# Layer 2 of a four-layer kernel in the memory's 128 channels, with a new bank limit and a later position table

## The chip, the cores and the metric

The kernel runs on one core of a Trainium2 chip. The metric is the device time of one execution in microseconds (us); the time of a kernel is the median of several executions. A profiled execution adds a trace of every instruction on the five engines: PE (TensorE, its weight loads listed as PEld), DVE (VectorE), ACT (ScalarE), POOL (GpSimd) and SP (SyncE, which here only issues transfers).

## The reference, cut to what matters

Four batches of 256 tokens x 256 channels pass four layers. Layers 0 and 3 are cross-attention blocks with 16 heads and a feed-forward part; layer 1 is self-attention, cross-attention and a gated feed-forward part. Layer 2, which the change rewrites, reads a memory of 256 rows x 128 channels per batch:

```
memory_proj = einsum('bme,de->bmd', memory, W_mem)                 # W_mem: 256 x 128
scores = einsum('bnd,bmd->bnm', hidden, memory_proj) / sqrt(256)
attn = softmax(scores)
memory_context = einsum('bnm,bmd->bnd', attn, memory_proj)
gate = sigmoid(concat([hidden, memory_context]) @ W_gate.T + b_gate)   # W_gate: 256 x 512
fused = hidden + gate * memory_context
return rmsnorm(fused, norm_w)
```

The memory is the context `ctx_1024`, which the other layers read too.

## The kernel before, in words

All arithmetic is in 32-bit floats. Two batches are in flight at a time (two slots), so that the four batches make two rounds. One batch's work in one phase is cut into steps such as `("qproj", 4, b, i)`; phases 0 and 4 are the 16-head attentions of layers 0 and 3 (called x), 1 and 2 the self- and cross-attention of layer 1, 5 its feed-forward part, 3 is layer 2, and 6 and 10 the feed-forward parts of layers 0 and 3.

The order of the steps on each engine is not written by hand. `schedule()` makes it on the host, before the kernel is built: a greedy planner with a table of costs (`WORK`), a list of what each step needs (`needs`), and earliest times for the start of the program (`FIRST`, `SECOND`). `streams` gives the order of steps inside one batch. The planner also deals out the eight PSUM banks: a matrix step takes a bank that is free, and `holder` says which later step gives it back. The scores of heads may be issued only while few banks are held by heads whose drain is not yet planned:

```python
if kind == "scores" and sum(1 for h, g in zip(holder, gone) if g is None and h[0][0] in ("scores", "probs", "flipped")) + TOGETHER[what] > HELD:
    continue
```

`TOGETHER` is 2 heads at a time in the x phases and 4 in self and cross; `HELD` is 4. Each engine then runs its own list in order, and semaphores per bank (`filled`, `drained`) carry the dependencies. SP walks the list of matrix steps and issues a load when a named step has filled its bank.

Layer 2 before, for each batch (a product is one 128 x 128 by 128 x 256 matrix product, which stands in the trace as two MATMUL records; a transpose of 128 x 128 is one record):

- `mem` 0 and 1: the memory projected to 256 channels in two layouts, `kmem` and `vmem`, 2 products each, copied out by ACT.
- `hT`: the stream transposed (4 transposes). `mscores`: 4 products; DVE takes the row maximum, ACT the exponential with its sums.
- `mprobsT`: 4 transposes. `mvalues`: 4 products; DVE divides by the sums while it takes the result, `mctx`, out of the bank.
- `mctxT`: 4 transposes of `mctx`, so that the gate can read it. `mgate`: 8 products (4 with the stream, 4 with `mctx`); DVE adds the bias, ACT applies the sigmoid.
- `fuse` and `fused`: DVE multiplies, adds to the stream and normalizes.

At the start, SP issues the loads of context, identity, stream, gains, masks, gates, positions, `iota` and rotary rows in that order; ACT and POOL issue the weights. DVE turns the masks into floats (`masks`), builds the one-hot position table (`pos`, lines 1395 to 1402), and computes the first normalization (`stats`, `norm`) that PE's first `hT` waits for. In DVE's list, `pos` stands between the masks of batch 0 and those of batch 1. The context lies in the buffer of `h` until it is transposed, so the context of the next round is loaded when `hT` of phase 10 has read `h`.

## Time and profile before

| what | before |
|---|---|
| three timed runs | 1003.84, 1008.38, 1010.39 us; median 1008.38 us |
| profiled execution, its own time | 1003.44 us |
| its span, first to last instruction | 1001.6 us (1.8 us lie around it) |
| mean granted TensorE clock | 0.959 of 2.4 GHz |
| busy: PE, PEld | 916.5 us (92%), 677.2 us (68%) |
| busy: DVE, ACT, POOL | 509.2 us (51%), 428.0 us (43%), 38.9 us (4%) |
| chain that ended last | PE 82%, DVE 9%, issue 3%, ACT 3%, DMA 2% |

Busy shares are means over stages with different limits; PE's busy time comes from modelled ends, so the spacing of matrix instructions is read from their starts or from the chain. "Issue" in the chain is time in which an engine waited for nothing that the profile shows. A granted clock of 1.00 is 2.4 GHz and 0.50 is 1.2 GHz; a value between is a mix of the two over time.

### The profile page before, as it was taken

How to read it: one execution, taken by the hardware profiler on the slowest of the kernel's cores; microseconds unless marked ns; L12 is line 12 of the kernel's file. 1: busy time of each engine (PE TensorE's matmuls, PEld its weight loads, DVE VectorE, ACT ScalarE, POOL GpSimd, SP SyncE). 2: the span in 40 equal slices, each digit the busy share in tenths (PEclk: the TensorE clock that was granted, in tenths of full speed). 3: DMA queues.
4: the chain of work that ended last, by engine and by line, in shares of the span. 5: the costliest groups of instructions: out<-in, count | busy, mean ns of one | idle time of the engine just before them, and what ended most of it. 6: DMA issues, size and time to landing. Idle time of an engine off the chain costs nothing.

```text
span 1001.6 us, 16738 instructions
## 1 busy us (share of the span) xinstructions
PE 916.5 (92%) x6224; PEld 677.2 (68%) x6224; DVE 509.2 (51%) x1872; ACT 428.0 (43%) x1074; POOL 38.9 (4%) x60
## 2 busy tenths in 40 slices
PE   1799989977899999999998899998888999999997
PEld 1577767555567878777776678755554778776776
DVE  0577733665454224848322993455454433377741
ACT  1575713233332236848227862232333403375841
POOL 3001010000000000000000001000000000000000
PEclk9899999997879999999999999989886999999999
DMA  9200210400000002002232001040000000200000
GB/s 320 91 1 1 85 43 1 170 3 1 1 1 1 1 1 84 1 19 79 73 108 84 1 1 44 1 170 2 1 1 2 1 1 1 84 1 1 1 1 22
DMA packets 23247, 37.69 MB, mean 38 GB/s; under 512 B 2400, under 2 KB 17328, under 8 KB 23168
## 3 DMA queue, kind: packets, MB, share of 16 engines
q1 hardware_dynamic: 20656, 29.97, 8.9%
q0 software_dynamic: 912, 3.51, 0.9%
q10 hardware_dynamic: 1600, 3.15, 0.9%
q8 instruction: 51, 0.84, 0.3%
q14 instruction: 28, 0.23, 0.1%
HBM read 35.57 MB, written 1.05 MB: 37 GB/s over the span
## 4 chain that ended last, share of the span: by engine, by line
PE 82%; DVE 9%; issue 3%; ACT 3%; DMA 2%; SPq 1%; POOL 0%; DVEq 0%; ACTq 0%
PE bank L1001 31%; PE bank L1015 18%; PE bank L906 8%; PE bank L990 6%; PE bank L978 5%; PE bank L951 5%; PE bank L1024 4%; PE bank L930 4%; DMA iota<-const_iota 2%; DVE masked L1459 1%; DVE probs L1477 1%; DVE h L1492 1%; PE bank L940 1%; DVE unread L1459 1%; DVE qc_tmp L1437 1%
## 5 line engine op out<-in xcount | busy, mean ns | idle before, releaser
L1276 ACT ACTIVATE probs<-masked,negmax 128x256 f32<-128x256 f32 x256 | 127.0, 498 | 33.6 <-DVE negmax L1459 20.4
L1459 DVE CUSTOM_DVE_ANT_0 masked<-bank,media 128x256 f32<-128x256 f32 x256 | 95.7, 420 | 63.8 <-PE bank L906 32.4
L1001 PE MATMUL bank<-hT,w_gu 128*128 128x256 f32 (+1 forms) x384 | 87.5, 382 | 0.0
L1477 DVE TENSOR_SCALAR probs<-probs,rsum 128x256 f32<-128x256 f32 x256 | 81.9, 362 | 4.6
L1001 PEld LDWEIGHTS bank<-hT,w_gu 128*128 128x128 f32 (+1 forms) x384 | 67.0, 179 | 17.6 <-issue 5.0
L951 PE MATMUL bank<-ident,probs 128*128 128x128 f32 x512 | 70.1, 278 | 8.5 <-DVE probs L1477 8.3
L951 PEld LDWEIGHTS bank<-ident,probs 128*128 128x128 f32 x512 | 57.1, 141 | 27.3 <-issue 24.8
L1294 ACT ACTIVATE probsT<-bank 128x512 f32<-128x512 f32 (+1 forms) x128 | 59.7, 555 | 32.7 <-PE bank L930 18.1
L906 PE MATMUL bank<-kT,qT 64*128 64x256 f32 x512 | 69.2, 400 | 0.0
L1001 PE MATMUL bank<-hT,w_q 128*128 128x256 f32 x256 | 61.0, 383 | 2.2 <-ACT hT L1216 2.2
L978 PE MATMUL bank<-probsT,v 128*64 128x256 f32 x512 | 61.7, 385 | 1.4 <-DVE probsT L1469 1.2
L1001 PE MATMUL bank<-hT,w 128*128 128x256 f32 x256 | 59.5, 382 | 2.5 <-ACT hT L1216 2.5
L1437 DVE TENSOR_REDUCE qc_tmp<-bank 128x2 f32<-128x512 f32 x64 | 39.7, 684 | 42.6 <-PE bank L906 42.6
L1015 PE MATMUL bank<-w,g_act 128*128 128x256 f32 x256 | 59.0, 382 | 1.6 <-ACT g_act L1239 1.6
L1015 PE MATMUL bank<-w_o,qT 128*128 128x256 f32 x256 | 56.9, 380 | 2.3 <-DVE qT L1485 2.3
L1001 PEld LDWEIGHTS bank<-hT,w_q 128*128 128x128 f32 x256 | 47.7, 190 | 15.9 <-issue 7.8
L906 PEld LDWEIGHTS bank<-kT,qT 64*128 64x128 f32 x512 | 46.0, 188 | 15.6 <-issue 11.2
L1015 PEld LDWEIGHTS bank<-w_o,qT 128*128 128x128 f32 x256 | 48.3, 190 | 11.0 <-issue 3.8
L1001 PEld LDWEIGHTS bank<-hT,w 128*128 128x128 f32 x256 | 47.1, 190 | 11.0 <-ACT hT L1216 3.2
L1015 PEld LDWEIGHTS bank<-w,g_act 128*128 128x128 f32 x256 | 47.5, 190 | 10.3 <-issue 4.5
L1508 DVE SCALAR_TENSOR_TENSOR x<-bank,gates,x 128x512 f32<-128x512 f32 x16 | 12.0, 750 | 81.9 <-PE bank L1015 81.9
L1328 POOL TENSOR_TENSOR rstd<-ms,half 128x2 f32<-128x2 f32 x32 | 22.2, 693 | 773.4 <-DVE ms L1366 563.9
(159 smaller groups left out, 1420.8 us busy)
## 6 DMA issues: line engine op xcount, KB each, us to landing
w<-L_W SPq DMA_DIRECT2D x8, 1024.0 KB, 7.6
w_kv<-L_Wkv SPq DMA_DIRECT2D x6, 512.0 KB, 4.6
w_q<-L_Wq SPq DMA_DIRECT2D x3, 1024.0 KB, 7.5
w_o<-L_Wo SPq DMA_DIRECT2D x3, 1024.0 KB, 5.6
w_gu<-L_v_gate SPq DMA_DIRECT2D x2, 688.0 KB, 4.5
w_gu<-L_l_gate SPq DMA_DIRECT2D x2, 688.0 KB, 5.8
w_gu<-L_v_up SPq DMA_DIRECT2D x2, 688.0 KB, 7.5
w_gu<-L_l_up SPq DMA_DIRECT2D x2, 688.0 KB, 8.9
```

Of the source, the lines that this page charges most:

```text
L906: last = mm(bank_of(key)[:, t * T:t * T + n], q[r:r + rows, j, tok(t)], k[r:r + rows, j, 0:n], start=True, stop=True, tile_position=(r, 0))
L930: last = mm(bank_of(key)[:, t * T:t * T + T - q0], k[r:r + rows, j, tok(t)], q[r:r + rows, j, q0:T], start=(phase == 2 or t == 0), stop=(p ...
L951: last = tr(bank_of(key)[:, at:at + P], probs[:, m % PROBS, t, k * P:(k + 1) * P], ident[:, :])
L978: last = mm(O[XD * (a % 2):XD * (a % 2) + XD, T * (a // 2):T * (a // 2) + T], v[s][:, k, hd * XD:(hd + 1) * XD], pt[:, k * T:(k + 1) * T], ...
L990: last = mm(O[32 * a:32 * a + 32, at + q0:at + T], columns, pt[:, k * T:k * T + T - q0], start=opens and k == 0 and at == 0, stop=closes a ...
L1001: last = mm(bank_of(key)[0:rows, cols], stationary, moving, start=(n == 0), stop=(n == len(terms) - 1))
L1015: last = mm(bank_of(key)[:, wide(t)], tiles[:, tok(t)], weights, start=(n == 0), stop=(n == len(terms) - 1))
L1276: last = nc.scalar.activation(probs[:, m % PROBS, t, :], masked[:, m % MASKED, t, :], ACT.Exp, bias=negmax[:, m % SMALL, t:t + 1], scale=-1.0,
L1294: nc.scalar.activation(probsT[:, n % PTS, 0:cols], src[:, 0:cols], ACT.Exp, scale=sign).then_inc(free, 1)
L1437: nc.vector.tensor_reduce(qc_tmp[s][:, :, i // 4, i % 4, CD], bank_of(step)[:, :].rearrange("p (t k) -> p t k", t=TT), AX_X, ALU.max, nega ...
L1459: last = nc.vector.tensor_tensor_reduce(out=less, in0=bank_of(step)[:, t * T:t * T + cols], in1=mask, scale=1.0, scalar=BIG, op0=ALU.add, ...
L1477: last = ts(p_t, p_t, rsum[:, m % SMALL, t:t + 1], None, ALU.mult)
```

## The change

It rewrites layer 2 so that the work with the memory stays in its 128 channels. Once per program, `memw` transposes `W_mem` back to 256 x 128 (2 transposes) and `gmem` multiplies it with the memory's half of the gate weight (2 products) into `w_gmem`. For each batch:

- `mem` and its two layouts are gone. `mq` projects the stream to the 128 channels (2 products, ACT copies it out with the scale).
- `mscores` multiplies `mq` with the transposed context that is already there (2 products). `mdivide`, a new DVE step, divides the probabilities before they are transposed; PE's `mprobsT` now waits for it by a new semaphore.
- `mvalues` reads the context's rows, now kept in a buffer of their own, `ctx_rows` (2 products, ACT copies out `mread`).
- `mctx` projects that once to 256 channels (2 products). Its bank is held until `fuse` has read it.
- `mgate` is in two parts on one bank: 4 products with the stream, as soon as `hT` is there, and 2 with `mread` and the folded weight. `mctxT` is gone.

Besides, `HELD` becomes 6; `pos` may not be planned before 30 us of the planner's time and `memw` not before 60; the context of the next round is loaded when `mvalues` has read `ctx_rows`, and the masks' raw integers lie in the region of the feed-forward weights.

```diff
-    main += r("hT", 3, 1) + r("mscores", 3, 1) + r("mprobsT", 3, 1) + r("mvalues", 3, 1) + r("mctxT", 3, 1) + r("mgate", 3, 1)
+    main += r("hT", 3, 1) + r("mq", 3, 1) + r("mscores", 3, 1) + r("mgate", 3, 1)
+    main += r("mprobsT", 3, 1) + r("mvalues", 3, 1) + r("mgate", 3, 2, 1) + r("mctx", 3, 1)
...
-    lists = [main, r("ckv", 2, 1) + r("stackT", 2, 2), r("mem", 3, 2) + r("kproj", 4, 4) + r("vproj", 4, 4)]
+    lists = [main, r("ckv", 2, 1) + r("stackT", 2, 2), r("kproj", 4, 4) + r("vproj", 4, 4)]
     if b == 0:
-        lists.append(r("rot", 1, 1))
+        lists += [r("rot", 1, 1), r("memw", 3, 1) + r("gmem", 3, 1)]
...
-        n("hT", 10, 0, 0, 4.0, b - SLOTS)
+        n("hT", 10, 0, 0, 0.0, b - SLOTS)
...
-         "rot": 40.0, "halves": 40.0}
+         "rot": 40.0, "memw": 60.0, "pos": 30.0, "halves": 40.0}
...
-SLACK, HELD = .04, 4
+SLACK, HELD = .04, 6
-CHAINS = {"hT", "mscores", "mprobsT", "mvalues", "mctxT", "mgate", "cq", "stackT", "again", "out"}
+CHAINS = {"hT", "mscores", "mprobsT", "mvalues", "mgate", "mctx", "mq", "cq", "stackT", "again", "out"}
...
-                elif kind in ("qk", "ckv", "cq"):
-                    hold = (({"qk": "rotary", "ckv": "ksplit", "cq": "qsplit"}[kind], p, b, i), 0)
-                elif kind == "mgate":
-                    hold = (st, 1)
+                elif kind in ("qk", "ckv", "cq", "mctx"):
+                    hold = (({"qk": "rotary", "ckv": "ksplit", "cq": "qsplit", "mctx": "fuse"}[kind], p, b, i), 0)
...
-        expert_raw = place("expert_raw", [P, SLOTS, T], I32)
+        expert_raw = place("expert_raw", [P, SLOTS, T], I32, at=w_ff + 29 * KB)
...
+                elif kind == "mvalues" and more:
+                    wait_filled(sp, step)
+                    load_ctx(b + SLOTS)
                 elif kind == "hT" and phase == 10 and more:
                     wait_filled(sp, step)
-                    load_ctx(b + SLOTS)
                     load_masks(b + SLOTS)
...
+                elif kind == "memw":
+                    pe.wait_ge(late_loaded, 16 * LATE_DMAS)
+                    turn(step, [w_memT[:, tok(k)] for k in range(KD)])
+                elif kind == "gmem":
+                    wait_drained(pe, ("memw", 3, 0, 0))
+                    products(step, [(slice(0, D), [(w_mem[:, k, :], w_gate[:, KD + k, :]) for k in range(KD)])])
+                elif kind == "mq":
+                    wait_drained(pe, ("hT", 3, b, 0))
+                    if b == 0:
+                        wait_drained(pe, ("memw", 3, 0, 0))
+                    products(step, [(slice(0, T), [(w_mem[:, k, :], hT[s][:, 0, k, :]) for k in range(KD)])])
                 elif kind == "mscores":
-                    wait_drained(pe, ("hT", 3, b, 0))
-                    wait_drained(pe, ("mem", 3, b, 0))
...
+                    wait_drained(pe, ("mq", 3, b, 0))
+                    products(step, [(wide(t), [(mq[s][:, tok(t)], ctxT[s][:, :])]) for t in range(TT)])
                 elif kind == "mprobsT":
-                    wait_drained(pe, ("mscores", 3, b, 0))
+                    pe.wait_ge(mprobs_ready, nth["DVE", ("mdivide", 3, b, 0)])
                     turn(step, [mprobs[s][:, t, tok(k)] for k in range(TT) for t in range(TT)])
                 elif kind == "mvalues":
                     wait_drained(pe, ("mprobsT", 3, b, 0))
-                    wait_drained(pe, ("mem", 3, b, 1))
-                    products(step, [(wide(t), [(mprobsT[s][:, k, tok(t)], vmem[s][:, k, :]) for k in range(TT)])
-                                    for t in range(TT)])
-                elif kind == "mctxT":
+                    products(step, [(slice(0, T), [(ctx_rows[s][:, k, :], mprobsT[s][:, k, :]) for k in range(TT)])])
+                elif kind == "mctx":
                     wait_drained(pe, ("mvalues", 3, b, 0))
-                    turn(step, [mctx[s][:, t, tok(k)] for k in range(KD) for t in range(TT)])
+                    products(step, [(wide(t), [(mread[s][:, tok(t)], w_memT[:, :])]) for t in range(TT)])
+                elif kind == "mgate":
+                    key = ("mgate", 3, b, 0)
+                    if i == 0:
+                        wait_free(pe, key)
+                        terms = [(hT[s][:, 0, k, :], w_gate[:, k, :]) for k in range(KD)]
+                    else:
+                        wait_drained(pe, ("mvalues", 3, b, 0))
+                        if b == 0:
+                            wait_drained(pe, ("gmem", 3, 0, 0))
+                        terms = [(mread[s], w_gmem)]
...
+                elif kind == "mq":
+                    copy(mq[s][:, :], src[:, 0:T], float(D) ** -0.5).then_inc(free, 1)
+                elif kind == "mvalues":
+                    copy(mread[s][:, :], src[:, 0:T]).then_inc(free, 1)
...
-                elif kind == "mvalues":
+                elif kind == "mdivide":
                     wait_drained(dve, ("mscores", 3, b, 0))
                     then(nc.vector.reciprocal(mrsum[:, s, :], msums[:, s, :]))
-                    wait_filled(dve, step)
                     for t in range(TT):
-                        last = ts(mctx[s][:, t, :], src[:, t * D:(t + 1) * D], mrsum[:, s, t:t + 1], None, ALU.mult)
-                    last.then_inc(free, 1)
+                        last = ts(mprobs[s][:, t, :], mprobs[s][:, t, :], mrsum[:, s, t:t + 1], None, ALU.mult)
+                    last.then_inc(mprobs_ready, 1)
...
                 elif kind == "fuse":
                     dve.wait_ge(mgate_ready, nth["ACT", ("mgate", 3, b, 0)])
-                    then(tt(mg[s], mg[s], mctx[s], ALU.mult))
+                    mctx = ("mctx", 3, b, 0)
+                    wait_filled(dve, mctx)
+                    tt(mg[s][:, :, :], mg[s][:, :, :], bank_of(mctx)[:, :].rearrange("p (t d) -> p t d", t=TT),
+                       ALU.mult).then_inc(drained[unit[mctx][0]], 1)
```

## Rows read from the trace of the kernel before

**Rows 1.** The page: busy time of PE, and shares of the chain.

```profile
PE   1799989977899999999998899998888999999997
PEclk9899999997879999999999999989886999999999
PE 82%; DVE 9%; issue 3%; ACT 3%; DMA 2%; SPq 1%; POOL 0%; DVEq 0%; ACTq 0%
```

**Rows 2.** Busy time by stretch: PE, PEld, DVE, ACT, POOL (instructions), granted clock, DMA share, GB/s.

```profile
38.50:143.50 105.00, 101.04 (x633) 77.35 (x632) 72.22 (x293) 62.89 (x180) 5.64 (x7) 1.00 0.09 31
...
180.00:290.00 110.00, 94.44 (x971) 59.87 (x964) 58.79 (x192) 33.20 (x76) 2.06 (x3) 0.86 0.08 30
290.00:388.00 98.00, 97.63 (x525) 76.18 (x524) 33.73 (x82) 30.18 (x53) 2.06 (x3) 1.00 0.07 22
388.00:480.00 92.00, 89.24 (x572) 66.92 (x571) 66.42 (x272) 66.87 (x187) 2.07 (x3) 1.00 0.08 27
480.00:541.00 61.00, 59.22 (x274) 47.49 (x274) 12.17 (x43) 18.44 (x33) 2.06 (x3) 1.00 0.23 75
...
680.00:780.00 100.00, 85.81 (x904) 54.61 (x904) 52.07 (x167) 30.14 (x67) 2.07 (x3) 0.83 0.01 1
780.00:878.00 98.00, 97.62 (x527) 75.93 (x527) 32.68 (x80) 30.64 (x54) 2.07 (x3) 1.00 0.07 22
878.00:966.00 88.00, 84.59 (x546) 63.87 (x544) 66.75 (x272) 64.36 (x183) 2.07 (x3) 1.00 0.00 1
```

**Rows 3.** The chain in order of time, merged: start us, us, what.

```profile
117.78 2.33 PE bank L951 x20
...
256.43 2.50 DVE qc_tmp L1437 x4
...
339.22 1.73 PE bank L1069 x8
```

**Rows 4.** Timeline of the start: start us, us, engine, line, instruction, idle before and releaser.

```profile
6.06 1.25 SPq L813 DMA_DIRECT2D expert_raw<-expert_mask  x1
8.30 0.43 SPq L830 DMA_DIRECT2D iota<-const_iota  x1
19.16 0.21 ACT L1197 ACTIVATE gates<-gates_raw 128x4 f32<-128x4 f32 x1 [14.53 <-DMA gates_raw<-gates]
19.69 3.76 PE L1001 MATMUL bank<-ctxT,w_kv 128*128 128x256 f32 x8 [12.58 <-ACT ctxT L1185]
24.14 0.29 DVE L1396 CAST pos_f<-pos_raw 128x256 f32<-128x256 int32 x1 [9.41 <-DMA iota<-const_iota]
26.12 0.29 DVE L1388 TENSOR_SCALAR media<-media_raw 128x256 f32<-128x256 uint8 x1
27.43 0.75 DVE L1359 BATCH_NORM_STATS2 stats<-x 128x6 f32<-128x256 f32 x2
29.58 0.73 DVE L1423 TENSOR_SCALAR h<-x,mv,rstd 128x256 f32<-128x256 f32 x2 [0.90 <-POOL rstd L1328]
30.36 1.11 PE L1024 MATMUL bank<-ident,h 128*128 128x128 f32 x4 [6.91 <-DVE h L1423]
```

**Rows 5.** Loads of the raw expert masks at the start, by tile: time to landing.

```profile
DMA to landing us min/median/max: 9.3/10.4/11.6
```

**Rows 6.** Groups by form, 340 to 400 us: xcount, busy us, mean ns, idle before.

```profile
L1185 ACT ACTIVATE vmem<-bank 128x512 f32<-128x512 f32 x2 | 1.2, 606 | 0.7 <-PE bank L1001 0.7
L1477 DVE TENSOR_SCALAR probs<-probs,rsum 128x256 f32<-128x256 f32 x8 | 2.5, 350 | 0.1
L1583 DVE TENSOR_SCALAR mctx<-bank,mrsum 128x256 f32<-128x256 f32 x4 | 1.8, 479 | 3.4 <-PE bank L1001 3.4
```

**Rows 7.** Timeline of PE: one product group at either clock, and one hand-over.

```profile
182.95 5.40 PE L1001 MATMUL bank<-w_qkv,hT 128*128 128x512 f32 x8 [1.75 <-DVE hT L1431]
195.37 3.60 PE L1001 MATMUL bank<-w_qkv,hT 128*128 128x512 f32 x8
437.96 3.72 PE L1001 MATMUL bank<-hT,w_q 128*128 128x256 f32 x16 [1.11 <-ACT hT L1216]
```

More of the change, by code:

```diff
@@ L752, in wait_free @@
                 pe.wait_ge(drained[b], n)
-        unit_kinds_act = {"ctxT", "kproj", "vproj", "qproj", "ff1", "v", "stackT", "mem", "gateup", "mctxT", "mprobsT", "again", "flipped"}
+        unit_kinds_act = {"ctxT", "kproj", "vproj", "qproj", "ff1", "v", "stackT", "memw", "gmem", "mq", "mvalues", "gateup", "mprobsT", "again", "flipped"}
         def turn_of(b, phase):
@@ L1053, in _ @@
                     pe.wait_ge(ctx_loaded[s], 16 * (b // SLOTS + 1))
-                    turn(step, [ctx_in_sb[s][:, t, 0:DC] for t in range(TT)])
+                    turn(step, [ctx_rows[s][:, t, :] for t in range(TT)])
                 elif kind == "hT":
@@ L1376, in _ @@
                 what = PHASES.get(phase)
-                if kind in ("out", "hT", "qk", "ff2", "gateup", "down", "ckv", "cq", "mgate", "rot", "mscores", "mvalues") and (kind, phase) != ("hT", 3):
+                if kind in ("out", "hT", "qk", "ff2", "gateup", "down", "ckv", "cq", "mgate", "rot", "mscores") and (kind, phase) != ("hT", 3):
                     src = bank_of(step)
```

86 lines of the change are left out of this document (41 added, 45 removed).

## The prediction

> **What bounds the kernel now.** I read the page first, for the engine that is short of time [rows 1]: PE is over 90% busy in most of the forty slices and carries 82% of the chain that ended last. That is a mean, so the second view is busy time by stretch [rows 2], where the reader should compare PE's time with the length of each stretch. Between 290 and 388 us, and again between 780 and 878, PE is busy 97.6 of 98 us: no other engine's wait matters there, and a matrix instruction less is its own length less. That is the feed-forward part of layer 1 with layer 2 of the round's first batch beside it; layer 2 of the second batch falls at the beginning of the next stretch (388 to 480), where PE still has 89.2 of 92 us and DVE and ACT about 67. The self- and cross-attention of layer 1 (180 to 290, 680 to 780) is another matter: PE is idle 15.6 and 14.2 us and its granted clock is 0.86 and 0.83. The third view is the timeline of the start [rows 4], where PE waits for something that is neither data nor arithmetic of its own.
>
> **Layer 2, matrix work.** The price comes from the chain [rows 3]: eight records of line 1069, which are four products, take 1.73 us in a row, 0.4325 us a product; twenty transposes take 2.33 us, 0.117 each. Before, a batch has 4 (`mem`) + 4 (`mscores`) + 4 (`mvalues`) + 8 (`mgate`) = 20 products and 8 transposes besides `hT`. After, it has 2 (`mq`) + 2 (`mscores`) + 2 (`mvalues`) + 2 (`mctx`) + 6 (`mgate`) = 14 products and 4 transposes. The difference is 6 x 0.4325 + 4 x 0.117 = 3.06 us a batch, 12.3 us for four. Once, `memw` and `gmem` add 2 x 0.117 + 2 x 0.4325 = 1.1 us of PE, in a time of PE saturation, so I count all of it. Net: 11.2 us less on PE. All four batches' layer 2 lie in the two full stretches or at the head of those that follow (388 to 480 and 878 to 966, where PE has 84.6 of 88 us [rows 2]), so I count it all as time.
>
> The chain inside layer 2 doesn't get longer in round trips: `mctxT` and its copy go, `mq` and its copy come. Off PE, DVE's division reads the probabilities in SBUF instead of a bank: 350 ns against 479 ns for each half [rows 6]. `mprobsT` newly waits for it, two divisions and a reciprocal later, about 0.9 us; the stream's half of `mgate` (4 products, 1.73 us) is placed ahead of it on PE and covers that. If PE has nothing else there, the chain costs 0.9 us a batch, 3.6 in all, which belongs to the second rival; with the other batch's steps beside it I take nothing. ACT loses two copies of 512 columns (0.6 us each [rows 6]) and gains smaller ones, so it is not late. `fuse` waits for `mctx`, whose 0.87 us follow the gate's second half while DVE adds the bias and ACT applies the sigmoid; behind it in DVE's list stand drains of heads, but the sigmoid is later. Nothing.
>
> **The start.** The second batch of masks and the first normalization are behind `pos` in DVE's list, and `pos` waits for `iota`, the last but one of SP's first loads: issued at 8.30, it holds DVE idle for 9.41 us until 24.14 [rows 4]. The five steps of `pos` end at 26.12, where the second masks begin; statistics start at 27.43, `h` is written at 30.31, and PE, which finished its first products at 19.69 + 3.76 = 23.45, has been waiting 6.91 us. With `pos` not before 30 us of the planner's time, DVE goes from masks to masks. The second raw masks are issued at 6.06 and land at most 11.6 us later [rows 5], at 17.7; from masks to `h` takes 30.31 - 26.12 = 4.2 us, so `h` is ready at 21.9, before PE is done with the first products at 23.45. The wait goes whole: 6.9 us. Late next is the gates' load, on which ACT and therefore PE's first product already wait until 19.16; that is untouched and would have to be moved for more. `pos` itself, 2.0 us of DVE, returns among the first heads. In the stretch from 38.5 to 143.5 DVE is busy 72 of 105 us and PE 101 [rows 2], so I count nothing for it and 2.0 in the range.
>
> **The context's load** moves from `hT` of phase 10 to `mvalues`. SP takes it in the order of matrix steps, so the wait stands ahead of the loads of layer 3's feed-forward weights and of the next round's attention weights only as long as those would have waited anyway. The stretch in which the second round begins, 480 to 541, has PE busy 59.2 of 61 us: the most that an earlier transpose of the context can give is 1.8 us. I take nothing. The masks' place adds no wait.
>
> **Six banks for heads.** The trace of before doesn't show this one. In self and cross a group takes four banks, so with four the next group may be planned only when none of the last is held; with six, when two are left. That is two drains earlier: a group's four drains in cross take 2.50 us [rows 3], so 1.25 us for a group at most, and only where PE has nothing else. From one side, the idle of PE in the two self and cross stretches is 29.8 us, of which a half, 15, is as much as I can believe: the rest stands at the ends of phases. From the other side, six of eight banks for heads leave two for everything else. A matrix step that has to wait for its own bank's copy costs the copy and its hand-overs: a wait of 1.11 us for two activations of 256 columns [rows 7], so some 0.7 us for one copy of 0.6 [rows 6]. Each batch in phase 4 has 4 `qproj`, 4 `kproj` and 4 `vproj` beside heads, 48 in all; if one in four waits, that is 12 x 0.7 = 8.4 us lost. Between 15 gained and 8.4 lost I take 3 us gained, nearer to nothing, since even now PE's idle time in the stretches with heads beside projections is small (2.8 of 92 us [rows 2]).
>
> **The sum.** Against the profiled execution: 1003.4 - 11.2 - 6.9 - 3 = 982.3 us, of which the 1.8 us around the span stay. The profiled execution is at the lower end of the three runs; carried to their median, 1008.4 - 21.1 = 987.3 us, 2.1% less. I predict 987.
>
> **What the Trainium skill says here.** The row: eight matrix records of 512 columns take 5.40 us after a wait of 1.75 us, and 3.60 us elsewhere [rows 7], so the clock was at its lower level, 1.2 GHz, for most of the first group. Its page "TensorE: Matmul & The Clock Gate", section "A second HAM failure mode: psum-queue depth-cycling", tells of a kernel in which cycling through PSUM banks left PE with brief idle times between groups, and the clock fell and rose with them; and "PSUM — Partial Sum Buffer", section "Summary: rules for kernel authors", advises emptying banks promptly because the memory is tight. Both speak against this change, which holds more banks for longer (six for heads, one for `mgate` from its first part, one for `mctx` until `fuse`). No row of before shows it for these steps; what it would do is the first rival.
>
> **Rivals.**
> *Too few banks; slower.* With six banks of scores, one of `mgate` and one of `mctx`, all eight are taken, and projections run one at a time. For it: the attention of phase 4 runs beside the second batch's layer 2. Against it: the planner prices a missing bank and takes another step. If all 48 projections waited, 48 x 0.7 = 34 us, and with the 18.1 us of the other two terms gained the time would be 1008.4 - 18.1 + 34 = 1024. It outweighs the gain from 18.1 / 0.7 = 26 waiting steps on.
>
> *The matrix work was not on the path.* If layer 2 waits on its chain of softmax and copies, PE's 11.2 us become idle time. For it: six hand-overs a batch, one after another. Against it: PE is full in just those stretches [rows 2]. Time: 1008.4 - 6.9 - 3 = 998.5.
>
> *The start gives nothing.* The change doesn't then do what it says: `pos` is later, but what the earlier heads win is lost again before 143 us, where PE, DVE and ACT share the work, or another load is late. For it: many loads land around 17 to 24 us. Against it: the wait has one named releaser. Time: 1008.4 - 14.2 = 994.
>
> *The bank limit fills the attention stretches.* The group of scores issued ahead keeps PE at work; half the idle time goes (15 us), and with it half of the time lost to the clock, 0.14 x 110 + 0.17 x 100 = 32 us. For it: the clock is low only where PE is idle between small steps. Against it: of PE's gaps there, many lie at reciprocals and normalizations that no further group can fill. Time: 1008.4 - 18.1 - 15 - 16 = 959.
>
> **How the numbers follow.** Forecast, 976 to 998: 0.56. Attention stretches filled, below 976: 0.14. Work not on the path, or no gain at the start, and in part both: 0.18, half of it within 1% of before. Too few banks: 0.12, most of it slower by over 1%. The predicted time is the forecast's 987. The range goes down to 987 - 12 (the rest of the 15) - 1.8 - 4 for the spread of runs = 969, and up to 987 + 3 + 8.4 + 2.0 + 4 = 1004, which also holds the second and third rival; outside lie the far ends of the first and the last. A change of under 1%, 10 us, could hardly be told from none here, since three runs of before lie 6.6 us apart. Faster by over 1%: 0.56 + 0.14 + 0.09 = 0.79. Within 1%: 0.09 + 0.03 = 0.12. Slower by over 1%: 0.09.
>
> **What would show it.** PE's instructions fall by 4 x (12 + 4) - 6 = 58 records. PE's first `hT` starts near 23.5 us instead of 30.4, without a wait for `h`. The two feed-forward stretches with layer 2 beside them, and the begin of those after them, are shorter by about 6 us a round, with PE still full. PE's idle in self and cross stays between 10 and 16 us a stretch. I am wrong if PE's waits name ACT copies of projections in the stretches of phase 4, if layer 2 shows idle PE, or if the clock of the attention stretches moves by more than 0.05.

## The result, and the profile after

The change made the kernel slightly slower. The median went from 1007.58 us (20 runs, 1003.84 to 1011.41) to 1012.57 us (20 runs, 1007.73 to 1017.83), ratio 1.0047 with a 95% interval of 1.0028 to 1.0066. The forecast was 987 us; 1012.6 lies outside the range of 969 to 1004.

The profiled execution took 1015.83 us (span 1013.9, clock 0.934). Its page, the lines that answer to [rows 1] and the totals:

```profile
PE 928.9 (92%) x6166; PEld 690.7 (68%) x6166; DVE 503.4 (50%) x1870; ACT 431.0 (43%) x1078; POOL 38.7 (4%) x60
...
PE   1999999879999999999999799988889999999977
...
PEclk9999999886669999999999999988777999999998
...
PE 79%; DVE 7%; issue 7%; DMA 3%; ACT 2%; SPq 1%; POOL 0%; POOLq 0%; DVEq 0%; ACTq 0%
```

PE has 6166 records, 58 fewer than the 6224 of before: the matrix work went as the change says. Yet PE is busy 928.9 us, 12.4 more than before. Time that PE is busy grows in two ways, more work or a lower clock, and the PEclk line shows the second: 6s and 7s where [rows 1] has a single 6 and otherwise 7s, 8s and 9s. A mean clock of 0.934 over 1013.9 us is 67 us short of full speed; 0.959 over 1001.6 is 41. That is 26 us more, against 11 us of work less; part of the time at the lower clock is idle, so the two needn't add up to the 12.4.

The stretches of [rows 2] are cut at fixed times, so a step can cross from one to the next. The following cuts both kernels at the same steps of the work, first before and then after: from the end of layer 0's feed-forward to the end of cross-attention (both batches of a round), from there to the end of the next round's layer 0 attention, and the same for the second round; the last line is the last batch alone. The layer 0 of the first round and the two feed-forward parts of layer 0, some 31 us each, are left out. A cut lies at the end of a named step; other steps may stand on either side of it, as the numbers of records show. Columns as in [rows 2].

```profile
175.50:315.00 139.50, 123.94 (x1249) 81.60 (x1250) 73.05 (x225) 45.51 (x98) 2.75 (x4) 0.89 0.09 32
315.00:624.80 309.80, 296.34 (x1666) 228.74 (x1666) 163.04 (x633) 157.31 (x418) 11.40 (x15) 0.99 0.12 40
656.20:803.80 147.60, 131.43 (x1290) 85.93 (x1290) 75.56 (x245) 49.36 (x105) 2.76 (x4) 0.86 0.09 30
803.80:981.10 177.30, 173.52 (x955) 135.02 (x955) 93.07 (x343) 84.33 (x218) 4.82 (x7) 1.00 0.04 13
981.10:997.80 16.70, 14.70 (x68) 12.17 (x66) 0.75 (x1) 3.41 (x6) 0.00 (x0) 1.00 0.05 17
```

```profile
178.20:324.50 146.30, 131.17 (x1079) 87.03 (x1080) 66.68 (x197) 42.06 (x89) 2.76 (x4) 0.78 0.09 30
324.50:636.30 311.80, 301.15 (x1689) 233.64 (x1689) 171.67 (x661) 160.79 (x421) 12.05 (x16) 0.99 0.12 39
667.30:809.10 141.80, 126.07 (x1079) 85.27 (x1079) 66.69 (x197) 42.05 (x89) 2.75 (x4) 0.81 0.09 31
809.10:953.30 144.20, 140.97 (x743) 110.77 (x743) 68.88 (x253) 67.05 (x166) 4.13 (x6) 1.00 0.05 15
953.30:1010.20 56.90, 45.80 (x249) 34.94 (x247) 20.95 (x85) 22.43 (x62) 0.69 (x1) 0.91 0.02 5
```

Three things are to be seen. In self and cross the clock fell from 0.89 and 0.86 to 0.78 and 0.81 (0.22 x 146.3 + 0.19 x 141.8 = 59 us short of full speed, where before has 0.11 x 139.5 + 0.14 x 147.6 = 36), while PE's idle time there stayed (15.6 and 16.2 us before, 15.1 and 15.7 after). These stretches even hold less work than before (1079 records each against 1249 and 1290), since heads of self-attention now run beside layer 0's feed-forward part. In the stretch with layer 2 and layer 3, 315.0 to 624.8 before, nothing became shorter: 309.8 and 311.8 us, with 23 records more inside the cut. And the last batch, which used to finish 16.7 us behind the other, now works alone for 56.9 us, with PE idle for 11.1 of them.

The start did what the prediction says. The rows answering to [rows 4]:

```profile
20.05 0.29 DVE L1410 TENSOR_SCALAR media<-media_raw 128x256 f32<-128x256 uint8 x1 [5.22 <-DMA expert_raw<-expert_mask]
...
21.99 0.20 ACT L1217 ACTIVATE gates<-gates_raw 128x4 f32<-128x4 f32 x1 [17.37 <-DMA gates_raw<-gates]
22.52 3.78 PE L1012 MATMUL bank<-ctxT,w_kv 128*128 128x256 f32 x8 [14.10 <-ACT ctxT L1205]
...
26.10 1.06 PE L1035 MATMUL bank<-ident,h 128*128 128x128 f32 x4
```

PE's first transpose of `h` starts at 26.10 without a wait, where it was 30.36 after a wait of 6.91 us. It isn't at 23.5 because in this execution the gates' load landed later, so that PE's first products started at 22.52 instead of 19.69.

### The profile page after: what moved, and what is told of

Same layout as the page of the kernel before. It is cut to its first block, busy times and chain, and to the rows that moved or that the text cites. A ratio compares the mean times of both kernels' runs of the same rounds, so it can differ in the third digit from the quotient of the medians.

```text
span 1013.9 us, 16622 instructions
## 1 busy us (share of the span) xinstructions
PE 928.9 (92%) x6166; PEld 690.7 (68%) x6166; DVE 503.4 (50%) x1870; ACT 431.0 (43%) x1078; POOL 38.7 (4%) x60
## 4 chain that ended last, share of the span: by engine, by line
PE 79%; DVE 7%; issue 7%; DMA 3%; ACT 2%; SPq 1%; POOL 0%; POOLq 0%; DVEq 0%; ACTq 0%
PE bank L1012 31%; PE bank L1026 15%; PE bank L917 8%; PE bank L1001 6%; PE bank L989 5%; PE bank L962 4%; PE bank L941 4%; PE bank L1035 4%; DMA gates_raw<-gates 1%; DMA out<-x 1%; DVE qc_tmp L1459 1%; PE bank L951 1%; PE bank L1110 1%; DVE unread L1481 1%; DVE stats L1381 1%
## 5 line engine op out<-in xcount | busy, mean ns | idle before, releaser
L1012 PE MATMUL bank<-hT,w_gu 128*128 128x256 f32 (+1 forms) x384 | 91.8, 396 | 1.4 <-DVE hT L1453 1.4
L1012 PEld LDWEIGHTS bank<-hT,w_gu 128*128 128x128 f32 (+1 forms) x384 | 70.8, 187 | 21.4 <-issue 5.1
L1499 DVE TENSOR_SCALAR probs<-probs,rsum 128x256 f32<-128x256 f32 x256 | 78.9, 351 | 4.6
L962 PE MATMUL bank<-ident,probs 128*128 128x128 f32 x512 | 67.9, 276 | 4.4 <-DVE probs L1499 3.4
L917 PE MATMUL bank<-kT,qT 64*128 64x256 f32 x512 | 66.1, 391 | 0.0
L1012 PE MATMUL bank<-hT,w 128*128 128x256 f32 x256 | 62.4, 397 | 3.3 <-ACT hT L1236 3.3
L1012 PEld LDWEIGHTS bank<-hT,w 128*128 128x128 f32 x256 | 49.5, 198 | 13.8 <-ACT hT L1236 4.0
L1205 ACT ACTIVATE probsT<-bank 128x512 f32<-128x512 f32 x85 | 46.5, 585 | 18.7 <-PE bank L962 18.7
```

The costliest lines, as they stand in the source:

```text
L917: last = mm(bank_of(key)[:, t * T:t * T + n], q[r:r + rows, j, tok(t)], k[r:r + rows, j, 0:n], start=True, stop=True, tile_position=(r, 0))
L962: last = tr(bank_of(key)[:, at:at + P], probs[:, m % PROBS, t, k * P:(k + 1) * P], ident[:, :])
L1012: last = mm(bank_of(key)[0:rows, cols], stationary, moving, start=(n == 0), stop=(n == len(terms) - 1))
L1205: return nc.scalar.activation(dst, src, ACT.Copy, scale=scale)
L1499: last = ts(p_t, p_t, rsum[:, m % SMALL, t:t + 1], None, ALU.mult)
```

## Experiments

Three parts can be undone one by one: the bank limit, the later position table, and layer 2 itself. Ratios are to the kernel before, with 95% intervals; 0.001 is about 1 us. The planner's order of everything follows from these edits, so each was read by its trace too.

**1. The new kernel with four banks.**

```diff
-SLACK, HELD = .04, 6
+SLACK, HELD = .04, 4
```

> The changed kernel with the bank limit for heads back at four, all else as changed. Theory 1 (the limit of six lets one batch's heads run ahead of the other's, the two batches drift apart, the self and cross stretches lose the dense products of a neighbour, and the granted clock falls there: it cost the change some 24 us): about 18 us under before, 0.982 of it, mean granted clock 0.95 to 0.97. Rival 2 (the rewritten layer 2 or the re-planned order as such costs the clock, whatever the limit): 0.995 to 1.01 of before, clock near 0.935. Rival 3 (layer 2's matrix work is off the path, the start alone gains): about 0.993.

Measured: 0.9935 (0.9915 to 0.9956), median 999.3 us, clock 0.952. Six banks cost the new kernel 11 us. Its self and cross stretches:

```profile
168.20:311.30 143.10, 124.11 (x1198) 82.00 (x1198) 72.86 (x225) 43.88 (x94) 2.76 (x4) 0.86 0.09 31
651.00:793.00 142.00, 122.95 (x1198) 80.65 (x1198) 72.77 (x225) 43.87 (x94) 2.76 (x4) 0.87 0.09 31
```

**2. The kernel before with six banks** (`HELD` 6 there).

> The kernel before with nothing changed but the limit of banks for heads, six instead of four. Theory 1: slower by what the limit costs, 20 to 26 us, 1.02 to 1.026 of before, clock about 0.935. Rival 2: 0.99 to 1.01, clock about 0.96.

Measured: 1.004 (1.0019 to 1.0061). The limit alone, on the old layer 2, slows the kernel by about 4 us. Its self and cross stretches:

```profile
183.20:329.10 145.90, 130.83 (x1079) 86.81 (x1080) 66.68 (x197) 42.08 (x89) 2.77 (x4) 0.78 0.09 30
672.40:820.60 148.20, 133.29 (x1080) 88.00 (x1080) 66.68 (x197) 42.27 (x89) 2.76 (x4) 0.76 0.09 30
```

The clock goes to 0.78 and 0.76 without any change in layer 2. The limit's price depends on what it stands with: 4 us here, 11 in the new kernel.

**3. Layer 2 alone**: as 1, and the position table as early as before.

```diff
-         "rot": 40.0, "memw": 60.0, "pos": 30.0, "halves": 40.0}
+         "rot": 40.0, "memw": 60.0, "halves": 40.0}
```

> The changed kernel with the limit at four and the position table planned early as before, so that the rewritten layer 2 stands alone. Theory 1: layer 2 gives its 11 us of matrix work, 0.989 of before, and PE's first transposes of the normalized stream wait some 7 us for it again. Rival 2: 1.00 to 1.015 of before, with a clock under 0.95. Rival 3: 0.998 to 1.002.

Measured: 1.0007 (0.9985 to 1.0028). So the three parts are, in the order 3, 1, after: layer 2 +0.7 us, the start -7.2, six banks +11.2, each uncertain by some 3 us; the sum is the +4.7 measured. Two of the three terms failed. In this run the last batch ends alone, as in the new kernel:

```profile
948.20:1002.30 54.10, 44.17 (x252) 33.01 (x250) 22.08 (x90) 22.15 (x63) 0.69 (x1) 0.94 0.02 6
```

**4. Six banks only for the heads of the x layers**, four in self and cross (the later position table kept).

```diff
-SLACK, HELD = .04, 6
+SLACK, HELD = .04, {"x": 6, "self": 4, "cross": 4}
...
-            if kind == "scores" and sum(...) + TOGETHER[what] > HELD:
+            if kind == "scores" and sum(...) + TOGETHER[what] > HELD[what]:
```

> The changed kernel with six banks for heads in the two 16-head layers only, four in self and cross attention. If the drift of the batches arises in the 16-head layers, it stays: 1.00 to 1.01 of before, clock about 0.935. If the damage is done by the groups of four heads in self and cross, which with six may be issued before the last group is drained, it goes: about 0.985, clock about 0.96.

Measured: 0.9888 (0.9857 to 0.992), some 5 us under four banks everywhere; the two intervals just touch.

**5. Six banks only in self and cross** (the dictionary with 4, 6, 6).

> The changed kernel with six banks for heads in self and cross attention only, four in the 16-head layers. If the limit's loss comes from self and cross alone, as the run with six in the 16-head layers only says: 1.007 to 1.013 of before, with the clock's loss in each self and cross stretch at 27 us or more (15 to 22 with four). If the two limits only hurt together: near 0.99.

Measured: 1.0086 (1.005 to 1.0123). Against 0.9935 with four banks everywhere, six in the x layers gain 5 us and six in self and cross lose 15. The profiled execution was the fastest of the ten, 1005.2 us against a median of 1018.2, so its trace shows only part of the loss: its clock is 0.83 and 0.81 in the two stretches, and with the feed-forward part just before them they take 170.9 and 172.5 us, against 167.7 and 166.5 in experiment 1; all the rest of the span together is 1.6 us shorter. The other executions have a mean clock of 0.925 to 0.933, against 0.944 in this one.

What PE did before the clock fell and rose is seen in the timeline. First the new kernel with six banks, then the same with four (experiment 1), both PE alone:

```profile
252.86 1.13 PE L941 MATMUL bank<-qc,kc 9*128 9x256 f32 x10 [1.13 <-DVE qc_tmp L1459]
253.98 1.12 PE L1035 MATMUL bank<-ident,h 128*128 128x128 f32 x4
...
258.04 2.09 PE L941 MATMUL bank<-qc,kc 9*128 9x256 f32 x16
260.06 1.94 PE L1001 MATMUL bank<-probsT,vc 128*32 128x256 f32 x16
...
264.92 1.07 PE L1001 MATMUL bank<-probsT,vc 128*32 128x256 f32 x16
...
297.18 3.35 PE L1012 MATMUL bank<-hT,w_gu 128*128 128x256 f32 x7 [0.70 <-DVE hT L1453]
```

```profile
284.76 3.72 PE L1012 MATMUL bank<-hT,w_gu 128*128 128x256 f32 x16
...
288.63 1.15 PE L917 MATMUL bank<-kc,qc 8*128 8x256 f32 x16
289.71 3.72 PE L1012 MATMUL bank<-hT,w_gu 128*128 128x256 f32 x16
293.36 1.15 PE L941 MATMUL bank<-qc,kc 9*128 9x256 f32 x16
...
299.33 1.07 PE L1001 MATMUL bank<-probsT,vc 128*32 128x256 f32 x16
```

The second number of each row is its time: sixteen records that use 9 of the array's rows take 2.09 us above and 1.15 below, those that use 32 columns 1.94 and 1.07: the same work at 1.2 and at 2.4 GHz. Above, both batches' heads follow one another with hardly a full product between them, and the first product of the feed-forward (`w_gu`, 128 x 128) comes at 297.18. Below, with four banks, the first batch is through with its heads sooner, and its feed-forward products stand between the second batch's heads from 284.76 on, at full clock.

Next, the clock over single stretches (third column from the right, 0.50 for 1.2 GHz), two of the new kernel and two of the kernel before:

```profile
226.70:243.70 17.00, 16.20 (x148) 9.99 (x152) 4.44 (x15) 6.38 (x15) 0.00 (x0) 0.50 0.00 1
271.10:288.10 17.00, 17.00 (x129) 9.49 (x132) 6.40 (x9) 7.34 (x15) 0.00 (x0) 0.50 0.01 1
```

```profile
738.10:746.90 8.80, 8.80 (x116) 6.00 (x116) 2.81 (x7) 3.74 (x8) 0.00 (x0) 1.00 0.01 2
746.90:757.10 10.20, 8.73 (x72) 4.39 (x68) 2.63 (x5) 4.79 (x10) 0.00 (x0) 0.50 0.00 1
```

In the new kernel several falls come right behind a wait of PE, such as the one at 254.0, behind a wait of 1.13 us. But the falls are not more in number: the trace has twelve in the two stretches, and eleven in experiment 1, where PE is idle for longer (19.0 us in either stretch, against 15.1 and 15.7). What grew is the time at the lower level, twice the 59 us that the clock is short of full speed, so about 118 us, against about 77 in experiment 1; from 271.1 to 288.1 PE was busy throughout and the clock stayed at its lower level. A wait isn't needed for a fall either: in the kernel before PE was busy for all of the 8.8 us from 738.1 to 746.9, mostly with products of 8 rows or 32 columns, and at the end of them the clock fell.

**6. More work to win the clock back.** The new kernel, unchanged but for two full products ahead of each of the 32 `again` steps of self and cross. They write a bank that is overwritten at once, and PE has 64 products, by [rows 3] some 27.7 us, more to do.

```diff
+DENSE = 2
...
+                wait_free(pe, ("again", phase, b, j))
+                for _ in range(DENSE):
+                    mm(bank_of(("again", phase, b, j))[:, 0:T], ident[:, :], w_ckv[:, 0:T], start=True, stop=True)
```

> The changed kernel with two products of full height and 256 columns put on PE ahead of every step that turns the self and cross queries again, 64 in all, whose results are overwritten: 27.7 us more matrix work at full clock. Theory E (the clock falls there for want of dense products among the narrow ones, not for want of idle time): the granted clock in the self and cross stretches rises from 0.78 and 0.81 to over 0.9 and gives back most of what is added, 0.995 to 1.012 of before (the changed kernel is at 1.005). Rival F (the clock follows something else): clock unchanged, 1.03 to 1.06 of before.

Measured: 1.000 (0.9964 to 1.0036) with the clock at 0.961. The kernel with the useless work is no slower than the one without it (1.0047); by the sum above, an estimate, it would have been some 28 us longer at the same clock. Its self and cross stretches:

```profile
177.70:310.60 132.90, 121.63 (x1132) 84.92 (x1130) 66.57 (x197) 41.95 (x89) 2.76 (x4) 0.94 0.10 33
658.30:801.40 143.10, 133.81 (x1132) 92.10 (x1131) 66.82 (x197) 42.07 (x89) 2.76 (x4) 0.84 0.09 31
```

The first stretch has 53 more records than after's and is 13.4 us shorter; the second is 1.3 us longer. So the clock's fall is the loss, and work put between the narrow products can win it back. That it is the kind of work isn't isolated by this run, since the added products also filled some of PE's waits: its idle time fell from 15.1 to 11.3 us in the first stretch and from 15.7 to 9.3 in the second. It fell more where the clock rose less.

**7. The start alone**: the kernel before with `pos` not before 30 us.

```diff
-         "rot": 40.0, "halves": 40.0}
+         "rot": 40.0, "pos": 30.0, "halves": 40.0}
```

> The kernel before with the position table planned 30 us later and nothing else. Start alone: PE's wait of 6.9 us for the first normalized stream goes and stays gone, 0.992 to 0.995 of before. If it is lost again before 143 us: 0.998 to 1.002.

Measured: 0.991 (0.9875 to 0.9944), 9 us.

**8. Less layer 2 in the old order.** The kernel before, with 6 of the 20 products of a batch's layer 2 left out: the second half of the scores' sum and the gate's products with the memory's result. The planner is told nothing, so the order stays.

```diff
-                        for k in range(KD):
-                            last = mm(bank_of(step)[:, wide(t)], hT[s][:, 0, k, tok(t)], kmem[s][:, k, :],
-                                      start=(k == 0), stop=(k == KD - 1))
+                        last = mm(bank_of(step)[:, wide(t)], hT[s][:, 0, 0, tok(t)], kmem[s][:, 0, :], start=True, stop=True)
...
-                                                for e in range(2) for k in range(KD)]) for t in range(TT)])
+                                                for e in range(1) for k in range(KD)]) for t in range(TT)])
```

> The kernel before, in its own order, with 6 of the 20 products of each batch's layer 2 left out (the second half of the scores' sum and the gate's products with the memory's result), so 24 x 0.4325 = 10.4 us less on PE and no step moved. Theory A (a matrix instruction less is its own length less, where PE is full; what took layer 2's gain away in the changed kernel was the new order): 10 us under before, 0.990. Rival B (the work was never on the path): 0.998 to 1.001.

Measured: 0.9906 (0.9868 to 0.9944). The stretches of layer 2 and layer 3:

```profile
318.60:624.70 306.10, 292.52 (x1642) 224.79 (x1642) 162.96 (x633) 157.31 (x418) 11.40 (x15) 0.99 0.12 41
803.10:975.40 172.30, 168.36 (x930) 130.63 (x931) 92.90 (x342) 84.28 (x218) 4.82 (x7) 1.00 0.04 13
```

They are 3.7 and 5.0 us shorter than before's 309.8 and 177.3, with PE's idle time unchanged (13.6 and 3.9 us). The products taken out are worth 24 x 0.4325 = 10.4 us; 8.7 came back here. So layer 2's matrix work does lie on the path as long as the order is the old one. That points to the new order as what lost it in experiment 3.

**9. Which order?** In the kernel before, `mem` stood ahead of layer 3's key and value projections in their list, and could only be planned late. Without it, these projections come earlier, layer 3's attention of a round's first batch goes ahead of the second's last feed-forward products, and the last batch ends alone (54.1 us in experiment 3, against 16.7). The first try puts the feed-forward of layer 1 into the planner's first rank (on top of experiment 3):

```diff
-    return (0 if st[0] in CHAINS else 1 if st[0] in ATT or st[1] in (5, 4) else 2, ATT.get(st[0], 3), st[2])
+    return (0 if st[0] in CHAINS or st[1] == 5 else 1 if st[0] in ATT or st[1] == 4 else 2, ATT.get(st[0], 3), st[2])
```

> The rewritten layer 2 alone (limit of four, early position table), with one word of the planner's rank changed: the matrix steps of layer 1's feed-forward part come before the other batch's attention of layer 3, so that the second batch is not put behind. Theory A: the tail in which only the last batch has work shrinks from some 54 us to under 20, and layer 2's matrix work shows: 0.985 to 0.992 of before, against 1.0007 without the edit. Rival B: 0.998 to 1.004 again, with idle PE in layer 2.

Measured: 1.0046 (1.0022 to 1.007). The last batch's lone stretch is back at 15.0 us, but PE's idle time between the end of the first round's cross-attention and the next layer 0's feed-forward part is 18.5 us, against 13.5 before, and self and cross are longer. The same edit on experiment 4:

> The changed kernel with six banks in the 16-head layers only, and the feed-forward part of layer 1 first in the planner's rank. Theory A: the three gains add up, start 7, layer 2 about 11, and some 4 from the 16-head layers: 0.976 to 0.982 of before. Rival B: no better than without the rank, 0.986 to 0.992.

Measured: 0.9872 (0.9842 to 0.9902), as experiment 4 within the intervals.

**10. The brake put back**: the key and value projections of layer 3 wait for the last gate and up products of the round's second batch (on experiment 3).

```diff
             if kind != "qproj":
                 n("down", 5, 3, 0)
+                n("gateup", 5, MT - 1, 0, 0.0, odd)
```

> The rewritten layer 2 alone (limit of four, early position table) and one need added to the planner: the key and value projections of layer 3 wait for the odd batch's last gate and up step. Theory C (the old memory projection, low in the planner's rank, stood ahead of these projections in their list and held them back; with it gone they go ahead of the other batch's feed-forward part, which is put off, and the last batch ends alone): the order around layer 2 is again that of before, the tail in which only the last batch works is under 20 us instead of 54, and layer 2's matrix work shows: 0.987 to 0.993 of before, against 1.0007 without the need. Rival D (any new order costs PE some ten us of idle and clock, wherever it differs): 0.998 to 1.005.

Measured: 1.0006 (0.9977 to 1.0035). The order around layer 2 is that of before again and the last batch ends 16.8 us behind the other. The time isn't better: by the end of the first round's cross-attention this run was 9.2 us behind before, where the planner had also put layer 0 of the first round in another order, and from there on PE was idle for 20.7 and 8.7 us where before has 13.5 and 3.8.

**11. The folded weight told late.** To keep layer 0's order, `memw` is told as coming at 250 us. Other than its expectation says, this run had the later position table, so its neighbours are experiments 1 and 7.

```diff
+                n("gateup", 5, MT - 1, 0, 0.0, odd)
...
-         "rot": 40.0, "memw": 60.0, "pos": 30.0, "halves": 40.0}
+         "rot": 40.0, "memw": 250.0, "pos": 30.0, "halves": 40.0}
...
-SLACK, HELD = .04, 6
+SLACK, HELD = .04, 4
```

> Layer 2 alone (four banks, position load as before), with the brake of the run before it of the same kind, and the folded weight's two steps (memw, gmem) told to the planner as coming at 250 us instead of 60, so that layer 0 of the first round keeps the order of the kernel before. Theory: with the order kept everywhere, layer 2's matrix work comes back as time: the run with the brake alone stood at 1.0006 and had lost 9 us in layer 0 of round 1, so ratio 0.992 (0.988 to 0.995), and the stretch of layer 2 to the feed-forward in each round stays 3 us shorter than before at most. Rival: the order in layer 0 has nothing to do with it, or the removed products come back as idle time of TensorE behind the chain of queries and layer norm: ratio 0.998 to 1.002, with TensorE's idle time in 315 to 636 us at 20 us where before has 13.5.

Measured: 0.9948 (0.9922 to 0.9974), no better than the start alone (0.991). Up to layer 2 the order was now before's, and the rival holds, with 20.8 us of idle time in the first stretch:

```profile
308.90:623.20 314.30, 293.46 (x1633) 226.05 (x1633) 164.83 (x636) 154.26 (x413) 11.42 (x15) 0.98 0.12 39
799.30:975.50 176.20, 167.51 (x922) 129.45 (x923) 93.79 (x343) 82.36 (x215) 4.83 (x7) 1.00 0.04 13
```

In the second line PE has 6.0 us less to do than before's 173.5, but 8.7 us idle instead of 3.8. The timeline shows where. First before, at the end of the round's first batch's attention in layer 3, then this run; `w_kv,ctxT` are the value products of the last batch.

```profile
910.44 3.73 PE L978 MATMUL bank<-probsT,v 128*64 128x256 f32 x32
914.10 2.84 PE L1001 MATMUL bank<-w_kv,ctxT 128*128 128x512 f32 x6
916.88 7.14 PE L1015 MATMUL bank<-w_o,qT 128*128 128x256 f32 x32
```

```profile
901.16 1.02 PE L1013 MATMUL bank<-w_kv,ctxT 128*128 128x512 f32 x2
...
902.47 1.02 PE L1013 MATMUL bank<-w_kv,ctxT 128*128 128x512 f32 x2
...
903.79 1.02 PE L1013 MATMUL bank<-w_kv,ctxT 128*128 128x512 f32 x2
...
906.19 1.95 PE L990 MATMUL bank<-probsT,v 128*64 128x256 f32 x16 [0.94 <-DVE probsT L1492]
911.26 7.14 PE L1027 MATMUL bank<-w_o,qT 128*128 128x256 f32 x32 [3.12 <-DVE qT L1508]
```

Before, three value steps of the last batch (two records each) covered the time in which DVE takes the last values out of their bank (`qT`). In the new kernel there is less layer-2 work to put between the heads, so the planner spends these three earlier, and at 908.1 PE has nothing and waits 3.12 us; experiment 13 tests that.

**12. The same for the fastest version** (experiment 4 with the brake, 14 below, and `memw` at 250).

> The fastest version so far (six banks in the layers over the stream, four in the two narrow attention layers, later position load, the brake) with the folded weight's two steps told to the planner as coming at 250 us instead of 60. The version it starts from stood at 0.9804. Theory (the order of layer 0 costs that version too): ratio 0.972 to 0.978. Rival (six banks change layer 0's order anyway, so the folded weight's place costs nothing there): 0.979 to 0.983.

Measured: 0.9843 (0.9808 to 0.9877), not better than the 0.9804 it started from. The folded weight's place shows no cost in that version.

**13. The value products kept back** (on experiment 11): the last three of a second batch's value projections are held until about the end of the first batch's values.

```diff
+            if kind == "vproj" and b % 2 and i:
+                n("values", 4, 3, -1, -2.0, b - 1)
```

> The run with the brake and the folded weight told late (four banks, later position load), with the last batch's value products of the second layer over the stream (three of four) held back until about the end of the other batch's values, where the kernel before has them. That run stood at 0.9948; its TensorE waited 3.1 us for qT before the output projection in each round, which two value products of 1.02 us each can cover. Theory (the removed products of layer 2 left the planner short of work to put in, so that it spent these products earlier and has none for the wait): the wait falls from 3.1 us to about 1 in each round and nothing longer appears, ratio 0.990 to 0.993. Rival (the waits move: the transposes of the probabilities, between which the value products stood, then wait for VectorE instead): idle time between 799 and 976 us stays at 8 to 10 us, ratio 0.994 to 0.997.

Measured: 0.9854 (0.9818 to 0.9891), 9 us faster than experiment 11. The profiled execution of this run was its longest, 1001.4 us against 991 to 994 of the others, at a mean clock of 0.952 against 0.957 to 0.960, so only its order and waits are read:

```profile
908.98 1.35 PE L965 MATMUL bank<-ident,probs 128*128 128x128 f32 x8 [0.70 <-DVE probs L1502]
...
913.16 1.98 PE L1015 MATMUL bank<-w_kv,ctxT 128*128 128x512 f32 x4
914.98 7.07 PE L1029 MATMUL bank<-w_o,qT 128*128 128x256 f32 x32
```

The wait for `qT` is gone; the transposes of probabilities wait a little more (2.4 us in all for `probs` in this stretch, against 1.1). PE's idle time falls from 8.7 to 6.2 us here and from 20.8 to 18.2 in the first round's stretch: 5 us of the 9. The other 4 are within the two intervals. Part of the 18.2 us is a wait at the change of rounds that before doesn't have:

```profile
518.58 0.66 PE L1038 MATMUL bank<-ident,h 128*128 128x128 f32 x4 [3.67 <-DVE h L1448]
```

**14. The best version**: experiment 4 with the brake, then with the value products kept back as well.

> The changed kernel with six banks in the 16-head layers only, and the added need of layer 3's key and value projections. Theory C: start 7, layer 2 some 10 and the 16-head layers' 4 add up, 0.977 to 0.983 of before. Rival D: 0.986 to 0.99, as without the need.

Measured: 0.9804 (0.9772 to 0.9837).

> The fastest version (ratio 0.9804: six banks over the stream, four in the narrow layers, later position load, the brake), with the same three value products held back. Theory: the wait for qT before the output projection falls by 2 us in each round, ratio 0.976 to 0.979. Rival (the transposes wait instead): 0.980 to 0.984.

Measured: 0.9738 (0.971 to 0.9767), median 982.14 us (980.83 to 984.85).

It is faster than both kernels: 26 us under the runs of before beside it (median 1008.08), 30 under the median of after. The whole of the change is in it, with three edits to what the planner is told: the limit of six in the x layers only, the brake, and the value products.

## Why the prediction was wrong

**The bank limit** is the term that failed most: 3 us gained was taken, between 15 gained and 8.4 lost; it measured 11 us lost (experiment 1 against after; 4 us on the old layer 2, experiment 2). Both bounds were built from the wrong resource, PE's idle time on one side and the wait for a bank's copy on the other. PE's idle time in self and cross hardly moved, and the waits on copies of projections in the x layers, on which the rival of too few banks rested, didn't come: there six banks gain some 5 us. The step that failed is the sentence on half of the idle time in self and cross. What the runs showed in its place is a longer time at the lower clock, 118 us against 77 (experiments 1, 2 and 5). A group issued ahead there lets both batches' heads run at the same time, all narrow products, and pushes the dense feed-forward products behind them; that the clock pays for this kind of work is read from the rows of experiment 5, and experiment 6 agrees with it without isolating it. The prediction did have the clock of these stretches in a rival, but with the sign that PE kept at work means a higher clock. It listed a move of the clock by more than 0.05 as a sign of being wrong, and 0.89 to 0.78 is that.

The prediction named the Trainium skill's page "TensorE: Matmul & The Clock Gate", section "A second HAM failure mode: psum-queue depth-cycling", which tells of a kernel whose clock went down and up over brief idle times of PE while it cycled through banks. The trace agrees in part: several falls come right behind a wait, 1.13 us for the one at 254.0. But idle time doesn't tell these kernels apart: experiment 1 has more of it in self and cross (19.0 us in either stretch) at clocks of 0.86 and 0.87 than after has (15.1 and 15.7) at 0.78 and 0.81, and the kernel before has a fall behind 8.8 us without idle time.

**Layer 2's matrix work** was sized rightly: 58 records fewer, and in the old order products of 10.4 us gave back 8.7 us (experiment 8). The step that failed is the reading that PE is full there and so a matrix instruction less is its own length less. That is a reading of one order, and this kernel's order is made anew by the planner when a step goes. The traces show these changes by the new order, and the runs what some of them cost:

- The last batch ends alone (54.1 us in experiment 3 instead of 16.7). Putting it back gave 8 us with six banks in the x layers (0.9888 to 0.9804) and nothing in experiments 9 and 10, where PE's idle time rose elsewhere.
- Layer 0 of the first round runs in a different order. Experiment 10 is 9.2 us behind by the end of cross-attention, but putting that order back shows no gain of its own in experiments 11 and 12.
- Waits that had been covered lie open by work now spent earlier: the value steps of experiment 13, about 9 us.
- At the change of rounds PE waits for the next batch's normalized stream `h`, behind the load of `x`. Before, DVE waits for this load too, but PE still has projections to do. First before, then after:

```profile
522.84 0.75 DVE L1359 BATCH_NORM_STATS2 stats<-x 128x6 f32<-128x256 f32 x2 [3.95 <-DMA x<-x]
527.90 0.60 PE L1024 MATMUL bank<-ident,h 128*128 128x128 f32 x4
```

```profile
561.62 0.75 DVE L1381 BATCH_NORM_STATS2 stats<-x 128x6 f32<-128x256 f32 x2 [3.85 <-DMA x<-x]
564.70 1.11 PE L1035 MATMUL bank<-ident,h 128*128 128x128 f32 x4 [5.20 <-DVE h L1445]
```

When the first three are mended by hand (experiments 11 and 13 together), the kernel stands at 0.9854, where the start alone stands at 0.991: some 5 us of the 11.2 return, though the two intervals overlap. That is the rival "the matrix work was not on the path" in its result, but not by its reason: the idle time didn't come from layer 2's chain of softmax and copies, which no large wait of PE names, but from heads of layer 3, the change of rounds and the end.

**The start** was right: 6.9 us predicted, 7.2 measured (experiment 3 against 1) and 9 when done alone (experiment 7), with no wait for `h` left. That the gates' load is late next was right too, and in the profiled execution it came 2.8 us later than before.

**The load of the context and the masks' place** were counted at nothing. No run isolates them. The raw masks' second load shows 5.22 us of waiting on DVE at the start, ahead of a time in which PE still waits for the gates, so it cost nothing there.

**What stays open.** Some 5 to 6 us of layer 2's work don't return even in experiment 13. Its first round's stretch has 18.2 us of idle time against 13.5 before, and the wait of 3.67 us for `h` at the change of rounds is most of the difference; no run mends it, so that it costs the time isn't shown. Whether the waits or the narrow products make the clock fall, and how much each, isn't separated by a run. Why the dense products of experiment 6 raise the clock much in the first round (0.78 to 0.94) and little in the second (0.81 to 0.84) isn't settled.

## What to carry to other kernels

- Where a planner orders the work, a removed step also removes what it held back and what it covered. Price such a change twice: the work in the old order (leave it out without telling the planner), and the new order's own losses (the last batch's lone time, and waits which had cover). Then put the old order's brakes back in words the planner understands; here that was worth 1.5% (0.9888 to 0.9738).
- More buffers let more work of one kind run at the same time. If that work uses little of the matrix array, keep a second kind between it; a limit that is right for one layer can be wrong for the next, so give each its own.
- When busy time rises though instructions fell, look at the granted clock of each stretch before anything else.

## What the runs showed of the hardware

- PE being busy was not enough to keep its clock up: in the kernel before it was busy for all of the 8.8 us from 738.1 to 746.9 at full clock, mostly with products of 8 rows or 32 columns, and then the clock fell to 0.50. In the new kernel it stayed at 0.50 from 271.1 to 288.1 us with PE busy throughout; sixteen records of 9 rows took 2.09 us instead of 1.15, of 32 columns 1.94 instead of 1.07.
- Adding 27.7 us of useless full products to such stretches, which also shortened PE's waits, went with a clock of 0.961 instead of 0.934 over the whole span, and the kernel wasn't longer for it (1007.3 against 1012.6 us).
